# One q and k projection per batch instead of two, the rotated half copied by ScalarE, and the rotation moved behind the normalization

## The edit

One projection a step is left; the weights' columns and the bias are reordered in the prologue (channel d of the head, then batch of the pair, then head), so that the turned half lies 64 partitions off. ScalarE copies the two halves of the bank crosswise into `turned`, before its exponential at k = 4. The rotation on VectorE, now reading the bank and `turned`, stands at k = 5 behind the row maximum and the normalization (`On`), where it stood at k = 4. GpSimd's second part moves behind the split of the maxima. The scratch in DRAM takes the new order, so a store covers 128 partitions and three stores a pair take the place of six. Copies of padding move in the prologue.

```diff
@@ sync
-                    for half in range(2):
-                        to = dst[bass.ds(pair, 1), half:half + 1].rearrange("n b c s t -> (n b c) s t")
-                        own = parts[C * half:C * half + C, at.odd_pair(5), qk_]
-                        sp.dma_start(to[:, PARTS * qk_:PARTS * qk_ + PARTS], own).then_inc(s_ptw[n], 16)
-                        if qk_:
-                            sp.dma_start(to[:, 2 * PARTS:SLOTS], own[:, 0:PARTS - 1, :]).then_inc(s_ptw[n], 16)
+                    to = scratch[pair].rearrange("s p t -> p s t")
+                    own = parts[:, at.odd_pair(5), qk_]
+                    sp.dma_start(to[:, PARTS * qk_:PARTS * qk_ + PARTS], own).then_inc(s_ptw[n], 16)
+                    if qk_:
+                        sp.dma_start(to[:, 2 * PARTS:SLOTS], own[:, 0:PARTS - 1, :]).then_inc(s_ptw[n], 16)
@@ gpsimd
                     nc.gpsimd.tensor_tensor(rest[:, h], qk[:, h], parts[:, p, h, 0, :], ALU.subtract).then_inc(s_r1, 1)
-                    nc.gpsimd.tensor_tensor(parts[:, p, h, 1, :], qk[:, h], parts[:, p, h, 0, :],
-                                            ALU.subtract).then_inc(s_p2, 1)
                 if at.has(2):
...
                 if at.has(6):
                     p, h = at.odd_pair(6), at.mod(2)
+                    nc.gpsimd.tensor_tensor(parts[:, p, h, 1, :], qk[:, h], parts[:, p, h, 0, :],
+                                            ALU.subtract).then_inc(s_p2, 1)
                     wait(pool, s_p2, at.value(1, 7))
+                    wait(pool, s_r1, at.value(1, 7))
@@ scalar, in the loop over k, ahead of the exponential
+                    if k == 4 and at.has(6):
+                        wait(act, s_proj, at.value(1, 7))
+                        wait(act, s_rope, at.value(1, 6))
+                        for half in range(2):
+                            nc.scalar.activation(turned[C * half:C * half + C], bank_b[C - C * half:P - C * half, 0:T],
+                                                 ACT.Copy).then_inc(s_turn, 1)
@@ vector
+            def turn_weights(n):
+                nc.vector.tensor_copy(w_qk[:, n, :].rearrange("p (d b h) -> p d b h", d=D, b=2),
+                                      w[:, 2 * n, :].rearrange("p (b d h) -> p d b h", b=2, d=D)).then_inc(s_wqk, 1)
...
-                    if k == 4 and at.has(6):
-                        h = at.mod(2)
-                        wait(dve, s_proj, at.value(1, 7))
-                        wait(dve, s_p1, at.value(1, 5))
-                        nc.vector.scalar_tensor_tensor(rc[:, h, :], bank_b[:, 0:T], bias[:, 2 * h:2 * h + 1],
-                                                       tab[:, 0, :], ALU.add, ALU.mult)
-                        nc.vector.scalar_tensor_tensor(rs[:, h, :], bank_b[:, T:2 * T], bias[:, 2 * h + 1:2 * h + 2],
-                                                       tab[:, 1, :], ALU.add, ALU.mult).then_inc(s_rope, 1)
                     if k == 5 and at.has(-1):
...
+                    if k == 5 and at.has(6):
+                        h = at.mod(2)
+                        wait(dve, s_turn, at.value(2, 14))
+                        wait(dve, s_p1, at.value(1, 5))
+                        nc.vector.scalar_tensor_tensor(rc[:, h, :], bank_b[:, 0:T], bias_qk[:, 2 * h:2 * h + 1],
+                                                       tab[:, 0, :], ALU.add, ALU.mult)
+                        nc.vector.scalar_tensor_tensor(rs[:, h, :], turned[:], bias_qk[:, 2 * h + 1:2 * h + 2],
+                                                       tab[:, 1, :], ALU.add, ALU.mult).then_inc(s_rope, 1)
@@ tensor, k == 4
-                        for r in range(2):
-                            last = nc.tensor.matmul(bank_b[:, T * r:T * r + T], w[:, r if even else 2 + r, :],
-                                                    source[:, p, :], start=True, stop=True)
-                        last.then_inc(s_proj, 1)
+                        nc.tensor.matmul(bank_b[:, 0:T], w_qk[:, 0 if even else 1, :], source[:, p, :],
+                                         start=True, stop=True).then_inc(s_proj, 1)
```

More of the change, by code:

```diff
@@ L122, in xattn_moe @@
     WIDE = 62
-    scratch = nc.dram_tensor("parts", (NB, SLOTS, C, T), BF16, kind="Internal").ap()
+    scratch = nc.dram_tensor("parts", (NP, SLOTS, P, T), BF16, kind="Internal").ap()
     with ExitStack() as stack:
@@ L140, in xattn_moe @@
         bias = sb("bias", [P, 6])
+        w_qk = sb("w_qk", [P, 2, P])
+        by_dim = sb("by_dim", [P, P])
+        bias_qk = sb("bias_qk", [P, 4])
+        turned = sb("turned", [P, T])
         beff = sb("beff", [P, 1])
@@ L264, in xattn_moe @@
         s_rope = sem("s_rope")
+        s_wqk = sem("s_wqk")
+        s_turn = sem("s_turn")
         s_qk = sem("s_qk")
@@ L405, in apart @@
         def apart(eng):
-            eng.wait_ge(s_w, 48)
+            eng.wait_ge(s_w, 80)
         block = stack.enter_context(nc.Block())
@@ L419, in _ @@
             sp.dma_start(bias[:], bias6).then_inc(s_w, 16)
-            sp.dma_start(tab[:], rope).then_inc(s_w, 16)
+            sp.dma_start(tab[:].rearrange("p a t -> p (a t)"),
+                         bass.AP(tensor=rope.tensor, offset=rope.offset,
+                                 ap=[[H * 2 * T, D], [0, 2 * H], [1, 2 * T]])).then_inc(s_w, 16)
             sp.dma_start(ident[:], ident_in).then_inc(s_w, 16)
+            for b in range(2):
+                sp.dma_start(by_dim[C * b:C * b + C],
+                             ident_in.rearrange("(d b h) c -> b d (h c)", d=D, b=2)[b]).then_inc(s_w, 16)
             sp.wait_ge(s_zero, 1)
@@ L458, in late_weights @@
                 for n in range(4):
-                    sp.wait_ge(s_ptw[n], (32, 64)[n % 2] * NP // 2)
+                    sp.wait_ge(s_ptw[n], (16, 32)[n % 2] * NP // 2)
                 sp.dma_start(sgu, shared_gu.rearrange("(c p) i -> p c i", p=P)).then_inc(s_late, 16)
@@ L493, in step @@
                     sp.wait_ge(s_pad, 3)
-                    sp.wait_ge(s_padc, 6)
+                    sp.wait_ge(s_padc, 3)
+                    sp.wait_ge(s_zero, 10)
                 if at.has(3):
@@ L497, in step @@
                     c = at.mod(4, 3)
-                    q_written, k_written = known(at.turns(3, 4, 32, 32)), known(at.turns(3, 4, 64, 64))
+                    q_written, k_written = known(at.turns(3, 4, 16, 16)), known(at.turns(3, 4, 32, 32))
                     used = known(at.value(8, 0))
@@ L504, in step @@
                     alone(s_ST, used)
[L506 to L511, removed]
+                    g = scratch[batch // 2]
+                    for dst, slot, turn in ((Q[c], 0, 0), (K[c], PARTS, P * T)):
+                        rows = [[2 * H * T, PARTS * D], [turn, PARTS], [1, H * T]]
                         sp.dma_start(dst[0:KR].rearrange("r h t -> r (h t)"),
-                                     bass.AP(tensor=g.tensor, offset=g.offset, ap=rows)).then_inc(s_stk[c], 16)
+                                     bass.AP(tensor=g.tensor, offset=g.offset + slot * P * T + batch % 2 * H * T,
+                                             ap=rows)).then_inc(s_stk[c], 16)
                 if at.has(1):
@@ L526, in step @@
                     n, qk_ = at.mod(4, 5), at.mod(2, 5)
-                    dst = scratch.rearrange("(n b) s c t -> n b c s t", b=2)
-                    for half in range(2):
-                        to = dst[bass.ds(pair, 1), half:half + 1].rearrange("n b c s t -> (n b c) s t")
-                        own = parts[C * half:C * half + C, at.odd_pair(5), qk_]
-                        sp.dma_start(to[:, PARTS * qk_:PARTS * qk_ + PARTS], own).then_inc(s_ptw[n], 16)
-                        if qk_:
-                            sp.dma_start(to[:, 2 * PARTS:SLOTS], own[:, 0:PARTS - 1, :]).then_inc(s_ptw[n], 16)
+                    to = scratch[pair].rearrange("s p t -> p s t")
[3 more added lines that the diff above has]
+                        sp.dma_start(to[:, 2 * PARTS:SLOTS], own[:, 0:PARTS - 1, :]).then_inc(s_ptw[n], 16)
             steps(sp, step)
@@ L606, in _ @@
                 pieces += [(V[i][:, :, :, :, 0:8], 0.0), (V[i][:, :, :, :, 9:32], 0.0), (V[i][:, :, :, :, 8:9], 1.0)]
+            pieces += [(Qf[i][PAD:P], 0.0) for i in range(1, 4)]
             for n, (piece, fill) in enumerate(pieces):
@@ L672, in step @@
                     nc.gpsimd.tensor_tensor(qk[:, h], rc[:, h], rs[:, h], ALU.add).then_inc(s_qk, 1)
-                    wait(pool, s_ptw[at.mod(4, 6)], at.turns(6, 4, 64 if h else 32))
+                    wait(pool, s_ptw[at.mod(4, 6)], at.turns(6, 4, 32 if h else 16))
                     nc.gpsimd.tensor_tensor(parts[:, p, h, 0, :], rc[:, h], rs[:, h], ALU.add).then_inc(s_p1, 1)
@@ L715, in _, with copy_pad @@
         def _(act):
+            def copy_pad(i):
+                nc.scalar.activation(Kf[i][PAD:P], Kf[0][PAD:P], ACT.Copy).then_inc(s_padc, 1)
             act.wait_ge(s_mv1, 4)
@@ L725, in step @@
             def step(at):
```

(20 more changed lines are left out.)

## The computation

```python
def _apply_rotary(pos, t):                       # q and k, 8 heads of 8 channels
    half = t.shape[-1] // 2
    rot = jnp.concatenate([-t[..., half:], t[..., :half]], axis=-1)
    return t * jnp.cos(pos) + rot * jnp.sin(pos)

q = split_heads(_proj(x, Wq, bq));  k = split_heads(_proj(c, Wk, bk));  v = split_heads(_proj(c, Wv, bv))
q, k = _apply_rotary(q_emb, q), _apply_rotary(k_emb, k)
scores = jnp.einsum('bhtc,bhsc->bhts', q, k) / math.sqrt(K_CH)
out = jnp.einsum('bhts,bhsc->bhtc', softmax(scores), v)
# then _proj(out, Wo, bo); and around it all:
x = x + xattn(layernorm(x), ctx)                 # x, ctx: (64, 64, 256)
x = x + ffn(layernorm(x))                        # 16 experts, the best 2 of each row, and a shared expert
```

## The kernel as it stood

| | |
|---|---|
| median of 3 runs | 777.32 us (776.42 to 783.3) |
| profiled execution | 777.44 us, its span 775.6 us |
| TensorE matmul | 715.4 us busy, 92% |
| VectorE | 601.1 us, 77% |
| ScalarE | 465.7 us, 60% |
| GpSimd | 419.4 us, 54% |
| chain that ended last | PE 79%, DVE 10%, issue 4%, POOL 4% |

### Its profile

How to read it: one execution, slowest core, us unless ns; L and a number is a source line. 1 busy time by engine, 2 the same in 40 slices (tenths; PEclk the granted TensorE clock), 3 DMA queues, 4 the chain that set the end, 5 groups by cost and what they waited for, 6 DMA issues and landing times.

```text
span 775.6 us, 19315 instructions
## 1 busy us (share of the span) xinstructions
PE 715.4 (92%) x6067; PEld 509.4 (66%) x6067; DVE 601.1 (77%) x1582; ACT 465.7 (60%) x1085; POOL 419.4 (54%) x742
## 2 busy tenths in 40 slices
PE   3599999999999999999999999998987999999995
PEld 2366766676666666666666666665556878888783
DVE  6978888999889788889978988897925644466666
ACT  4157777777767576676767767676762155554451
POOL 5545554555665565656655665664244116665663
PEclk9999999999999899999999999999999999999999
DMA  9577444444545354454555445444245435578765
GB/s 281 148 188 194 130 114 137 123 134 119 138 136 138 106 141 125 129 140 126 142 136 138 124 139 139 123 132 135 67 135 193 151 93 164 171 261 272 267 214 182
DMA packets 98514, 118.76 MB, mean 153 GB/s; under 512 B 14316, under 2 KB 82671, under 8 KB 98416
## 3 DMA queue, kind: packets, MB, share of 16 engines
q1 hardware_dynamic: 91552, 100.59, 46.2%
q0 software_dynamic: 6864, 16.93, 6.2%
HBM read 76.80 MB, written 42.11 MB: 153 GB/s over the span
## 4 chain that ended last, share of the span: by engine, by line
PE 79%; DVE 10%; issue 4%; POOL 4%; ACT 1%; DMA 1%; another core or an unknown queue 0%; DVEq 0%; POOLq 0%; ACTq 0%
PE bank_s L1275 14%; PE bank_o L1258 14%; PE bank_st L1305 12%; PE bank_st L1426 9%; PE bank_b L1290 6%; PE bank_s L1444 4%; PE bank_st L1236 4%; DVE M L1049 3%; PE bank_b L1312 2%; PE bank_a L1360 2%; PE bank_s L1243 2%; DVE st L854 2%; PE bank_b L1351 2%; PE bank_a L1328 1%; PE bank_b L1319 1%
## 5 line engine op out<-in xcount | busy, mean ns | idle before, releaser
L1049 DVE TENSOR_REDUCE M<-bank_s 128x2 f32<-128x512 f32 x512 | 340.1, 683 | 63.6 <-PE bank_s L1275 61.6
L741 ACT ACTIVATE Pr<-bank_st 128x512 f32<-128x512 f32 x503 | 290.3, 597 | 112.4 <-PE bank_st L1305 102.0
L1275 PE MATMUL bank_s<-QK 72*128 72x256 bf16 x1024 | 202.0, 281 | 14.5 <-DVE M L1049 7.7
L1305 PE MATMUL bank_st<-QK 98*128 98x256 bf16 x1006 | 195.5, 276 | 3.0 <-ACT Pr L741 2.3
L672 POOL TENSOR_TENSOR work<-work 128x256 f32<-128x256 f32 x64 | 46.5, 727 | 193.1 <-DVE work L1083 193.1
L1275 PEld LDWEIGHTS bank_s<-QK 72*128 72x128 bf16 x1024 | 90.9, 100 | 77.2 <-DVE M L1049 39.7
L1258 PE MATMUL bank_o<-Pr,wide 128*32 128x256 f32 x2048 | 140.5, 390 | 0.5 <-ACT Pr L741 0.5
L706 POOL DMA_INDIRECT results<-Pr,ids_out x79 | 78.5, 994 | 79.7 <-issue 47.6
L1305 PEld LDWEIGHTS bank_st<-QK 98*128 98x128 bf16 x1006 | 91.0, 99 | 39.4 <-ACT Pr L741 15.0
L1426 PE MATMUL bank_st<-QK,xn 128*128 x316 | 82.1, 382 | 0.7 <-issue 0.7
L1258 PEld LDWEIGHTS bank_o<-Pr,wide 128*32 128x32 f32 x2048 | 56.5, 110 | 35.6 <-issue 14.4
(11 more groups left out here) (157 smaller groups left out, 1054.8 us busy)
## 6 DMA issues: line engine op xcount, KB each, us to landing
QK<-parts SPq DMA_DIRECT2D x128, 288.0 KB
parts<-parts_sb SPq DMA_DIRECT2D x128, 96.0 KB, 2.3
wide<-slots SPq DMA_DIRECT2D x79, 130.0 KB
ctx_kv<-ctx_dram SPq DMA_DIRECT2D x64, 128.0 KB, 2.4
xT_all<-results SPq DMA_DIRECT2D x14, 512.0 KB
X<-x_dram SPq DMA_DIRECT2D x8, 512.0 KB, 6.9
parts<-parts_sb SPq DMA_DIRECT2D x64, 64.0 KB, 2.1
QK<-w_gu SPq DMA_DIRECT2D x8, 512.0 KB
```

The lines of the kernel that those rows point to most:

```text
L741: nc.scalar.activation(Pr[k][:], bank_of_scores(at.r, k)[:], ACT.Exp, scale=SCALE).then_inc(s_exp, 1)
L1049: nc.vector.tensor_reduce(M[:, c, 2 * ORDER[k]:2 * ORDER[k] + 2], bank_s[S_BANK[c][k]][:].rearrange("p (a s) -> p a s", a=2), AX.X, ALU.ma ...
L1275: last = nc.tensor.matmul(bank_s[S_BANK[at.mod(2)][k]][:, T * t:T * t + T], Q[c][0:KR, ORDER[k], P * t:P * t + P], K[c][0:KR, ORDER[k], :] ...
L1305: last = nc.tensor.matmul(bank_of_scores(at.r, k)[:, T * s:T * s + T], K[c][0:MROW + 2, ORDER[k], P * s:P * s + P], Q[c][0:MROW + 2, ORDER ...
```

## On the chip

New time over old: 0.982, so faster.

The changed kernel took 765.4 us (median of 10 runs, 764.0 to 767.1) against 780.1 us of the kernel before in the same session (10 runs, 775.2 to 783.3): ratio 0.982, interval 0.980 to 0.985. The forecast was 784 us and slower; it is 1.8% faster.

A forecast was written before the change was run, and what follows sets the result against it. TensorE and VectorE were taken as nearly tied, each waiting for the other; -0.52, +0.45 and +0.2 us a step gave in all +0.1 us, about 8 us over 64 steps: 784 us, range 750 to 806.

The forecast's parts named there:

- the sum: Per step: -0.52 us matmul, +0.45 held bank, +0.2 later exponential and split; +0.1 us, about 8 us over 64 steps.
- the saving of the projection: TensorE: removing one of two projections, together 1.03 us, saves half, 0.52 us a step; mostly lost at the transpose.
- the faster side of that range: Waits fall into slack, maxima of rows five and six come earlier: about 750 us; faster by over 1% had chance 0.33.
- the 33 us of the projection: TensorE: 0.52 us a step over 64 steps, saved if nothing else bound.
- The held bank: TensorE may not reuse bank_b until the rotation, moved behind sixth maximum and normalization, has read it; +0.45 us a step.
- The later exponential: Two ScalarE copies, 0.77 us, before the fifth exponential, which frees the seventh score tile's bank; +0.2 us with later split.
- The later split of the maxima: GpSimd, waiting for the rotation, starts about 0.8 us later, delaying TensorE's next-step maxima; +0.2 us with the later exponential.
- Moving one GpSimd subtraction behind the split: GpSimd: the fourth instruction, of about 0.7 us, moves behind the split of the maxima and wins 0.7 us back.

## Looking back

### Why the prediction was wrong in direction and right about the step

**The main cause.** The changed kernel is 14.7 us faster (765.4 against 780.1 us), and moving GpSimd's indirect stores alone gives as much. These stores write rows for the experts to DRAM, in every second step between 190 and 525 us. The change does not mention them; it puts one more GpSimd subtraction ahead of them and delays the rotation that GpSimd waits for, so that they start 1.0 us or more behind the start of the value products (TensorE's matmuls of exponentials and values, into `bank_o`) and no longer beside it. With the stores alone made to wait for the value products, the kernel before took 765.2 us. With the stores put back beside the value products, the changed kernel took 796.0 us. The profiled times show where: 18 pairs of steps with stores took 309.6 us before and 292.3 us after, and everything else together became 6.9 us longer (a net 10.4 us in these two profiled runs; the medians differ by 14.7). Some 4.5 of these 17.3 us lie in two pairs in which the granted clock was 0.50 for a while, by estimate.

**The step that failed: the sum was read from one step and multiplied by 64, and the stores' place was put at nothing.** The prediction added the saving of the projection (-0.52 us a step), the bank that the later rotation holds (+0.45), and the later exponential and split of the row maxima into bf16 parts (+0.2), and treated all 64 steps as alike. They are not. In 20 steps of the kernel before a store of 1.0 us starts within 0.25 us of the value products' start, and what reads those products came 1.9 to 2.8 us behind that start instead of 1.17 us, 22 us in sum. The sum has no term for that, and the change took the delay away. The timeline that the prediction was read from, at 312 us, lay in the stretch with stores; the two stores ten microseconds earlier, the first of them beside the value products, were not followed. A pair of steps took 15.8 us up to 190 us and 17.2 us behind it, which the distance between two instructions that occur once a pair would have shown at once.

**The range held by luck.** 765.4 us lies inside 750 to 806 us, but the faster side of that range stood for TensorE keeping most of the 33 us of the projection, and it kept none of them.

**The projection saves 0.52 us a step: sized right, and lost as forecast.** In steps without stores TensorE's busy time in 112 us fell from 110.8 to 106.0 us while a pair grew from 15.8 to 16.1 us, that is +0.17 us a step. The prediction said +0.1 us. Against the kernel before with its stores made to wait, all of the change together is worth nothing: 765.4 against 765.2 us.

**The held bank, +0.45 us: right that the transpose comes no earlier, not right that the rotation is what costs.** The transpose of the normalized output, which needs the bank of the rotation, started 4.96 us behind the value products' start before and 5.10 us after, and it now follows the end of the rotation by 0.16 us, where it had followed the normalization. But with the rotation back in its old place it started at 5.15 us, and pairs without stores stayed at 16.1 to 16.4 us: then the normalization came later, since VectorE waited 0.40 us for ScalarE's copies. That kernel took 779.9 us, against 782.4 us of the kernel before in the same session. So in the changed kernel the late rotation is needed for the gain; it was forecast as a cost. Only a part of why is known: the stores then start 0.5 to 1.0 us behind the value products' start, but what reads the products is late by 1.9 us in sum only, so most of the loss is not that delay, and its cause stays open.

**The later exponential: real, but not binding.** TensorE waited 0.40 us in each step for the exponential behind the two ScalarE copies. Taking that wait away, with the copies one position later, brought 0.08 us a pair and 2.5 us in all (762.9 us), since the transpose of the output then waited 0.89 us instead of 0.41, and the transpose of the split maxima waited 0.31 us for GpSimd.

**The later split of the maxima: right, and the one that set the pace once the copies were out of the way.** GpSimd started its sums 1.1 to 1.3 us later in a step, not 0.8, and the split came 0.45 to 0.7 us later. With the copies later and one more GpSimd subtraction behind the split, a pair fell from 16.04 to 15.75 us and the kernel took 755.1 us.

**Moving one GpSimd subtraction behind the split was taken as a small help for that split.** Alone, in the kernel before, it gave 769.1 us: about 11 of the 14.7 us, since it also moves the next stores about 0.7 us back, from beside the start of the value products to 0.48 us or more behind it.

**The costs outside the steps were left out.** The first copy of the transposed output comes 3.2 us later. In the prologue VectorE's cast of the identity matrix waited for the loads of `by_dim` and starts at 9.04 us instead of 6.71 (line, and in brackets the idle time and its releaser, changed kernel):

```profile
9.04 0.23 DVE L888 CAST ident_b<-ident 128x128 bf16<-128x128 f32 x1 [2.22 <-DMA by_dim<-ident_dram]
```

The added bias product and copies follow, and the sum that makes the output's bias starts at 10.94 us instead of 7.45. No run takes the prologue apart.

### What to carry to other kernels

Before a per-step sum is multiplied by the number of steps, lay out the time of each step from one instruction that occurs once a step: steps that differ in length hide a cost that the average row does not show. When a change moves instructions on an engine that also issues DMAs, follow where those DMAs land beside the matmuls, even if the change does not touch them. And before crediting a saved matmul, make the change's side effects alone in the old kernel: here one added wait, which holds the stores back, gave the whole gain.

### What the runs showed of the hardware

An indirect store issued by GpSimd (1.0 us on its row) beside the value products (16 records of fp32 matmuls, 128*32 by 128x256) holds up what waits for them by 0.7 to 1.6 us if it starts between 0.56 us before and 0.15 us behind their start, at a granted clock of 1.00 (only in the last two steps of the first part, 0.4 to 0.5 us before, it is 0.4 to 0.5 us). If it starts at 0.63 to 0.84 us the delay is 0.05 to 0.24 us, and at 0.89 us or later there is none; but at 0.48 us there is none either, in ten steps of two kernels, so it is not simply the length of the overlap. Which part of the store does it is open. The Trainium skill, page "DMA: Bandwidth & Descriptors", section "SWDGE vs HWDGE vs iDMA", says that GpSimd writes the descriptors of its DMAs to rings in SBUF; no run here shows whether these writes are what the matmuls meet. TensorE's rows stay at 1.08 us in such a step. Two steps of the kernel before, at 257 and 293 us, were late by 0.9 us with no store near; there the granted clock was 0.50, and the rows of the products take 1.99 us. Nor is it shown that matmuls other than the value products suffer: stores that start 1.0 to 1.3 us behind run beside score and projection matmuls, and pairs with stores are then on average within about 0.1 us of quiet ones in the changed kernel (16.24 against 16.13 us).
